# One step of the layer schedule reordered: value products of all heads in one place, the reciprocals' transposes after the projection of v

**Trace summary.** How to read it: one execution, slowest core, us unless ns; L and a number is a source line. 1 busy time by engine, 2 the same in 40 slices (tenths; PEclk the granted TensorE clock), 3 DMA queues, 4 the chain that set the end, 5 groups by cost and what they waited for, 6 DMA issues and landing times.

```text
span 4438.9 us, 90701 instructions
## 1 busy us (share of the span) xinstructions
PE 4231.1 (95%) x28864; PEld 2596.5 (58%) x28864; DVE 3510.5 (79%) x8101; ACT 3091.3 (70%) x6997; POOL 2222.5 (50%) x3208
## 2 busy tenths in 40 slices
PE   5999999999999999699999999999999999999997
PEld 2223232323233222478788788887778878788886
DVE  3898989898888895477777777777788888888886
ACT  1687777777777787366767767677677676776764
POOL 6545454545545440355545555454455555555552
PEclk7899999999999999799999999999999999999999
DMA  2000000000000000110000000001111010110100
GB/s 83 11 11 20 11 21 11 23 9 23 9 24 17 6 16 13 50 30 28 21 27 22 24 28 22 25 24 35 33 38 31 28 33 28 34 32 28 33 23 27
DMA packets 133218, 112.49 MB, mean 25 GB/s; under 512 B 22344, under 2 KB 130716, under 8 KB 132764
## 3 DMA queue, kind: packets, MB, share of 16 engines
q1 hardware_dynamic: 128428, 106.15, 7.8%
q10 hardware_dynamic: 4336, 0.54, 0.1%
HBM read 70.46 MB, written 27.26 MB: 22 GB/s over the span
## 4 chain that ended last, share of the span: by engine, by line
PE 55%; DVE 2%; POOL 1%; ACT 1%; issue 1%; DMA 0%; SPq 0%; POOLq 0%; DVEq 0%; ACTq 0%
PE l_psum L906 11%; PE l_psum L907 11%; PE l_psum L908 11%; PE l_psum L1060 6%; PE l_psum L1086 5%; PE l_psum L1069 5%; PE l_psum L1048 3%; PE l_psum L1075 2%; PE l_psum L1101 1%; PE l_psum L1027 1%; DVE l_probs L1259 0%; POOL l_work_a L1369 0%; DVE l_x_out L1326 0%; POOL l_rot L1372 0%; DVE l_w L1223 0%
## 5 line engine op out<-in xcount | busy, mean ns | idle before, releaser
L477 DVE TENSOR_REDUCE a_row_max<-a_psum 128x1 f32<-128x512 f32 x2048 | 1304.8, 682 | 94.4 <-PE a_psum L363 80.1
L431 ACT ACTIVATE a_probs<-a_psum 128x512 f32<-128x512 f32 x2048 | 1131.8, 606 | 350.3 <-PE a_psum L379 347.3
L363 PE MATMUL a_psum<-a_stacks 48*128 48x512 f16 x2048 | 682.9, 387 | 8.6 <-DVE a_row_max L477 7.1
L379 PE MATMUL a_psum<-a_stacks 50*128 50x512 f16 x2048 | 650.5, 382 | 17.6 <-ACT a_probs L431 14.8
L386 PE MATMUL a_psum<-a_probs,a_v_ones 128*17 128x512 f32 x4096 | 539.0, 598 | 0.0
L379 PEld LDWEIGHTS a_psum<-a_stacks 50*128 50x128 f16 x2048 | 151.6, 93 | 643.3 <-issue 542.3
L1183 ACT ACTIVATE l_probs<-l_probs,l_neg_max 128x256 f32<-128x256 f32 (+1 forms) x1024 | 496.7, 490 | 11.0 <-DVE l_neg_max L1259 11.0
L1369 POOL TENSOR_TENSOR l_work_a<-l_work_a,l_work_b 128x512 f32<-128x512 f32 x256 | 394.6, 1541 | 185.5 <-DVE l_work_a L1249 183.7
L1176 ACT COPY l_probs_t<-l_psum 128x512 f32<-128x512 f32 (+1 forms) x512 | 284.7, 556 | 291.1 <-PE l_psum L1069 285.4
L1259 DVE CUSTOM_DVE_ANT_0 l_probs<-l_psum,b_mask 128x256 f32<-128x256 f32 (+1 forms) x1024 | 355.0, 403 | 123.8 <-PE l_psum L1060 122.5
L1361 POOL TENSOR_TENSOR l_inv_norm<-l_clipped,b_exponent 128x16 f32<-128x16 f32 x128 | 375.4, 2933 | 10.7
(11 more groups left out here) (146 smaller groups left out, 9809.9 us busy)
## 6 DMA issues: line engine op xcount, KB each, us to landing
l_x<-x_scratch SPq DMA_DIRECT2D x128, 128.0 KB, 4.7
l_rope<-rope_scratch SPq DMA_DIRECT2D x128, 128.0 KB, 4.1
a_x_in<-x SPq DMA_DIRECT2D x8, 1024.0 KB, 5.4
a_x_res<-x SPq DMA_DIRECT2D x8, 1024.0 KB, 5.4
x_scratch<-a_x_out SPq DMA_DIRECT2D x64, 128.0 KB, 1.7
x_scratch<-l_x_out SPq DMA_DIRECT2D x64, 128.0 KB, 3.9
l_x_in<-x_scratch SPq DMA_DIRECT2D x64, 128.0 KB, 4.4
out<-l_x_out SPq DMA_DIRECT2D x64, 128.0 KB, 1.7
```

The lines of the kernel that those rows point to most:

```text
L363: pe.matmul(max_banks[s.n % 3], stacks[rows, s.slot, 0, pair, s.t * P:(s.t + 1) * P], stacks[rows, s.slot, 1, pair, s.part * HALF:(s.part ...
L379: pe.matmul(score_banks[s.n % 3], k_rows, q, start=True, stop=True).then_inc(scores_ready, 1)
L431: act.activation(probs[:, s.n % (2 * GRP)], score_banks[s.n % 3], ACT.Exp, scale=float(INV_SCALE)).then_inc(probs_ready, 1)
L477: dve.tensor_reduce(row_max[:, s.part, s.j, s.t:s.t + 1], max_banks[s.n % 3], AX.X, ALU.max, negate=True)\
```

**Timings so far.**

| what | value |
|---|---|
| time, median of 3 (lowest, highest) | 4433.8 us (4432.4, 4434.35) |
| profiled execution: its time, its span | 4440.72 us, 4438.9 us |
| TensorE busy, share of the span | 4231.1 us, 95% |
| VectorE, ScalarE, GpSimd busy | 79%, 70%, 50% |
| chain that ended last, TensorE's share | 55% |
| 2000 to 4400 us: second scores (L1060) waiting for the sum of `mlp_out` (L1326) | 7.8 us, 29 times |
| same stretch: scores (L1060) waiting for the maxima (L1259) | 5.1 us, 5 times |
| same stretch: `p_transpose` (L1069) waiting for the copy of the reciprocals (L1189) | 3.0 us |
| the four exponentials of a turn whose tile is the first window of a sequence | 2765.91 to 2767.46 us |

**Reference program.**

```python
def _layer(x, wqkv, qs, ksc, wo, lg, lb, w1, b1, w2, b2):
    q, k, v = split(shift_token(x) @ wqkv)            # 8 heads of 64
    q, k = l2norm(q) * qs, l2norm(k) * ksc
    q, k = rotary_xpos(q, k)
    o = local_attention(q, k, v)                      # windows of 128 queries; keys: own and previous window
    x = x + o @ wo
    h = layer_norm(shift_token(x)) * lg + lb
    a, g = split(h @ w1 + b1)                         # 2 x 682
    return x + (a * gelu(g)) @ w2 + b2
```

**Change tried.** In each turn `spread` moves from between the two score steps' start to behind the projection of v; `p_transpose` of the last two heads moves ahead of it; the projection of v and the norm's transposes move ahead of the second scores; `attend` of heads 0 to 3 moves next to that of heads 4 to 7. No instruction is added or removed.

```diff
         add("ln_apply", s - 5)
         add("window_scores", s - 2, 0)
         add("squares", s - 1)
-        add("spread", s - 3)
         add("exp", s - 2, 0)
         add("exp", s - 2, 1)
-        add("attend", s - 3, 0)
+        add("p_transpose", s - 3, 3)
+        add("rope_sin", s - 1)
+        add("project_v", s - 2)
         if phase == 3:
             add("mlp_out", s - 11)
-        add("p_transpose", s - 3, 3)
-        add("rope_sin", s - 1)
+        add("spread", s - 3)
+        add("ln_transpose", s - 5)
         add("window_scores", s - 2, 1)
         if phase == 3:
             add("finish_mean", s - 11)
-        add("ln_transpose", s - 5)
         add("load", s + 2)
         add("bias", s - 8)
-        add("project_v", s - 2)
+        add("attend", s - 3, 0)
         add("attend", s - 3, 1)
```

**Outcome.** Change in run time: +2.5%.

The changed kernel took 4548.85 us in the median of four runs (4546.82 to 4553.2), against 4434.08 us before: a ratio of 1.0253, with a 95% interval of 1.0238 to 1.0267. That is 115 us more. The profiled execution took 4550.55 us, its span is 4548.8 us.

The account below looks back on a forecast made before the run. TensorE was taken to bound the layers; 117 us of new waits less 34 us of returns gave net 83 us slower, or 4517 us, taken as 4520 us, between 4465 and 4570.

Parts of the forecast that it names:

- Who bounds: In the layers: TensorE bounds, busy 398.4 of 400 us at full clock, so any new wait goes to the end nearly whole.
- The size of the wait: Before the reciprocals' transposes: TensorE stands 1.3 us in 80 turns, 0.8 us in 16 first windows, 117 us in all.
- No wait in turns with mlp_out: In a quarter of the turns, an mlp_out (2.1 us) in between means TensorE stands for nothing.
- The returns: Across the turns: 13 us from joined value products, 16 from relieved waits, some 5 in turns that split weights.
- The term that was mis-sized: In the turns that also split weights: some 5 us more was to come back.
- The other side: At the turn bank: copy early enough that only returns are left, 4400 us; faster by over 0.2% had chance 0.09.

**Why the forecast held, and where one term was off.**

**The main cause.** The change put the transposes of the reciprocals behind those of the last two heads in one PSUM bank, the turn bank, and ScalarE's copy that empties this bank behind four exponentials. TensorE, which is busy over 99% of the ordinary turns before, had nothing to do for 1.46 us in a full turn (one without mlp_out whose tile is not the first window of a sequence, 5 of 8 turns) and 0.87 us in a first window: 98 waits and 152.7 us in the trace. With nothing but that copy put ahead of the exponentials, the kernel took 4441.55 us beside 4437.95 us for the kernel before (ratio 1.0002, interval 0.999 to 1.0014), and the wait was 1.8 us. That is the cause of the 115 us. In the turns that split weights the same wait was longer and brought a lower granted clock of TensorE behind it, which is part of the 115 us and went with the same edit.

**Who bounds.** The forecast said that TensorE bounds the layers and that any new wait of it is paid nearly whole. It was. In ordinary turns a full turn grew by 1.25 us and none of it was made up later.

**The size of the wait.** The forecast worked it out as 1.3 us in a full turn and 0.8 in a first window, from the times of one turn: when the maxima are there, four exponentials, one copy, against what TensorE has to do until then. The copy ended 4.5 us after the first scores began, as forecast, and TensorE went on at 4.6. TensorE was ready after 3.0 us instead of 3.2, because its products ran quicker in their new neighbourhood. From start to start the wait cost 1.6 us, 0.26 of which only took back what that quicker running had gained: a gain ahead of a wait is lost in it.

**No wait in turns with mlp_out.** Right: in the first layer these turns were 0.07 and 0.68 us shorter.

**The returns.** The forecast had 34 us coming back: 13 from joining the value products, 16 from waits relieved, 5 in the turns that split weights. The first two are about right. 32 value products in a row took 1.90 us where two groups took 2.05. The waits for the sum of mlp_out, for the maxima and for the copy of the reciprocals were 22.5 us in the whole trace before and 0.2 us in the changed one, while two others grew by 5.9 us. In ordinary turns a full turn should have grown by 1.2 us and grew by 1.25, a first window by 0.7 and grew by 0.63; over all turns that split no weights the sum of starts gives 82 us, where the forecast's terms give 75.

**The term that was mis-sized: the turns that split weights.** The forecast had 5 us coming back there. In these fourteen turns the changed kernel lost 32 us, where ten full turns at 1.2 us and two first windows at 0.7 us, less those 5, would have made 8. This is most of the distance between the 4520 us forecast and the 4549 us measured. The trace of the changed kernel shows how, in such a turn (TensorE's first scores began at 3231.86):

```profile
3232.45 0.96 ACT L1148 CAST l_w<-l_stage 128x912 fp32r<-128x912 f32 x1
...
3233.44 1.11 DVE L1223 TENSOR_TENSOR l_w<-l_stage,l_w 128x912 fp32r<-128x912 f32 x1 [2.29 <-ACT l_w L1148]
...
3235.78 0.51 ACT L1183 ACTIVATE l_probs<-l_probs,l_neg_max 128x256 f32<-128x256 f32 x1 [1.45 <-DVE l_neg_max L1259]
...
3238.38 0.91 PE L1075 MATMUL l_psum<-b_ident,l_inv_wide 128*128 128x128 f32 x4 [3.40 <-ACT l_probs_t L1176]
...
3239.65 2.08 PE L1060 MATMUL l_psum<-l_k_t,l_q_t 64*128 64x256 f32 x8
3241.66 2.13 PE L1086 MATMUL l_psum<-l_probs_t,l_v 128*64 128x128 f32 x32
```

ScalarE's and VectorE's halves of the split stand first in the turn, so the maxima and the exponentials come 1.9 us later than in an ordinary turn (3.92 us after the scores began, not 1.98), and the wait is 3.40 us instead of 1.46; in one of the fourteen turns it is 4.75. The lateness was to be seen before the change, where it made such a turn 1.5 us longer than an ordinary one (20.85 us), and it was counted as relieved, not as lengthening the new wait.

The longer wait brought a second cost, which the forecast had not at all: behind it TensorE's granted clock fell. The columns are the stretch and its length in us, the busy times of TensorE matmul, TensorE weight load, VectorE, ScalarE and GpSimd, and then the granted clock. Around the wait in the changed kernel:

```profile
3231.00:3238.00 7.00, 3.98 (x25) 2.68 (x23) 4.71 (x14) 4.59 (x12) 0.85 (x3) 1.00 0.28 77
3238.00:3242.00 4.00, 3.62 (x18) 2.47 (x20) 2.00 (x5) 2.10 (x5) 3.63 (x2) 0.58 0.16 53
3242.00:3256.00 14.00, 14.00 (x102) 11.65 (x98) 10.25 (x25) 9.41 (x21) 6.43 (x6) 1.00 0.02 5
```

The same turn whole, in the kernel before, in the changed kernel, and with the copy alone put ahead:

```profile
3169.49:3190.34 20.85, 19.53 (x136) 15.31 (x135) 16.32 (x41) 15.98 (x37) 10.28 (x9) 1.00 0.14 38
...
3231.86:3256.01 24.15, 20.75 (x135) 16.25 (x135) 16.82 (x41) 16.10 (x37) 10.32 (x9) 0.93 0.12 33
...
3177.69:3198.89 21.20, 19.34 (x135) 15.37 (x134) 16.40 (x41) 15.78 (x37) 10.27 (x9) 1.00 0.13 38
```

The clock was at the 1.2 GHz level for most of 3238 to 3242 us, right after TensorE had stood for 3.40 us, and at 2.4 GHz in the rest of the turn. The eight scores took 2.01 us from start to start, where 1.07 is usual, and the whole stretch from the reciprocals' transposes to the next turn's scores took 17.63 us instead of 16.07. So the turn is 3.5 us longer than an ordinary one of the changed kernel: 1.94 by the longer wait and 1.56 behind it, while the clock was low. After the ordinary waits of 1.46 us the granted clock stayed at 1.00.

Nine of the fourteen turns grew by 3.1 to 4.3 us each. In all nine the mean granted clock was 0.85 to 0.93 in the changed kernel and 1.00 in the kernel before. They grew by 20 us more than ordinary turns did; at 1.56 us each, about 14 of these are the clock's, which is an estimate from the turn shown. With the copy alone put ahead, the four of them that lie behind 3160 us of the kernel before had a granted clock of 1.00 again and were 2.6 to 3.0 us shorter than in the changed kernel.

**The rival with VectorE.** That the time goes because the second scores and their maxima come later was not in the forecast. It is real but was hidden: moving the norm behind the second scores in the changed kernel made it slower, 4574.85 us; once the first wait was gone, the same move took the kernel from 4441.55 to 4395.42 us.

**The other side.** The forecast saw its chief danger in the copy coming early enough to leave only returns, and priced that at 4400 us. With the copy put early by hand the kernel took 4441.55 us: the returns were there, but the wait for the late maxima, which that price left out, took as much. Only with the norm's transposes put back behind the second scores as well did it take 4395.42 us beside 4440.74 us for the kernel before; that this is near 4400 doesn't confirm the price, as the list is another.

**What to carry to other kernels.**

Where one list orders all engines, moving a step moves its part on each of them: for each moved step, ask what each engine has ahead of its part, above all for the copy that frees a shared PSUM bank. Put such a copy ahead of long work that isn't urgent (four exponentials, 2 us, here), and the operations that free a bank for the next product ahead of those whose inputs come late. Two waits in a row hide each other: take the first away before judging the second, as the same edit (the norm's transposes put behind the second scores) cost about 24 us with the first wait in place and brought 46 us without it.

Price a wait also in the turns that carry extra work for the engine waited for; here 14 of 128 turns bore 32 of 115 us. Then look at the granted clock behind the longest waits: a wait of 3.40 us here was followed by 1.56 us more for the same products.

**What the runs showed of the hardware.**

The order of shapes on TensorE has a price. The same four transposes of the probabilities (128x128), behind value products, took 0.41 us from start to start when a 128-row product followed, and 0.58 us when scores (64 rows) followed. The reciprocals' transposes, behind the projection of v, took 0.43 us ahead of the norm's transposes and 0.53 us ahead of scores. The projection of v took 1.47 us ahead of transposes and 1.57 us ahead of value products; 32 value products in a row took 1.90 us, two groups of 16 took 1.03 and 1.02. Arranged well, as with the copy ahead of the exponentials and the norm behind the second scores, this gave 0.3 us in every full turn against the kernel before (19.40 to 19.10), with no work removed. The Trainium skill, in "TensorEngine Tiling (Array Packing)", section Tiling Modes, says that changing the tiling mode, unlike changing the tile within a mode, drains TensorE. The traces agree in that 0.10 to 0.17 us more stand where the shape changes; that such a change of shape is a change of tiling mode, and that the time is a drain, they don't show.

The idle time that is printed for TensorE is less than what a wait costs. 1.46 us printed was 1.6 us from start to start; 0.34 us printed was 0.59; 0.36 us was lost with nothing printed. The Trainium skill, in "Perfetto Trace Analysis", section Tensor Engine Instruction, says that the end of a product is an estimate of the profiler, not an observation; that fits, and the distances between starts are the safer measure.

TensorE's granted clock can fall behind a wait in the middle of busy work. After waits of 1.46 us it stayed at 1.00, the 2.4 GHz level. In the turn shown above, after a wait of 3.40 us, it was 0.58 in the mean from 3238 to 3242 us, and eight scores took 2.01 us instead of 1.07.
